# Residual add of the switched FFN on GpSimd, layer norm statistics alone on VectorE

**Trace summary.** How to read it: one execution, slowest core, us unless ns; L and a number is a source line. 1 busy time by engine, 2 the same in 40 slices (tenths; PEclk the granted TensorE clock), 3 DMA queues, 4 the chain that set the end, 5 groups by cost and what they waited for, 6 DMA issues and landing times. The chain is left out here.

```text
span 1680.6 us, 25868 instructions
## 1 busy us (share of the span) xinstructions
PE 1349.2 (80%) x8470; PEld 661.3 (39%) x8475; DVE 1117.5 (66%) x2072; ACT 823.3 (49%) x1724; POOL 257.6 (15%) x444
## 2 busy tenths in 40 slices
PE   5889926799999999999999978998964567557665
PEld 5556613112222222222222246776654363344535
DVE  5534467889999999999999655443436646214753
ACT  2122214288888888888888732332216122212512
POOL 0524414121012102300000000701440000000000
PEclk9999968689999999999999986999996788658678
DMA  7101121111222111112221019101120000000001
GB/s 224 37 28 46 46 78 15 14 22 25 27 26 26 25 25 24 24 25 27 26 26 16 5 34 261 54 1 33 47 61 25 11 4 7 0 0 2 1 10 51
DMA packets 50909, 60.51 MB, mean 36 GB/s; under 512 B 10928, under 2 KB 39312, under 8 KB 49520
## 3 DMA queue, kind: packets, MB, share of 16 engines
q1 hardware_dynamic: 46400, 50.07, 14.5%
q0 software_dynamic: 4352, 8.99, 1.6%
q10 hardware_dynamic: 48, 0.04, 0.0%
HBM read 32.00 MB, written 16.40 MB: 29 GB/s over the span
## 5 line engine op out<-in xcount | busy, mean ns | idle before, releaser
L1307 DVE TENSOR_REDUCE at_negm<-at_ps_s 128x1 f32<-128x1024 f32 x512 | 606.0, 1221 | 28.5 <-PE at_ps_s L1389 21.7
L1372 ACT ACTIVATE at_pT<-at_ps_p 128x512 f32<-128x512 f32 x1024 | 537.8, 602 | 94.4 <-PE at_ps_p L1402 90.4
L1389 PE MATMUL at_ps_s<-a_KT,a_QT 48*128 48x512 bf16 x1024 | 344.9, 396 | 5.6 <-DVE at_negm L1307 3.0
L1402 PE MATMUL at_ps_p<-a_QT,a_KT 50*128 50x512 bf16 x1024 | 319.2, 385 | 31.0 <-ACT at_pT L1372 25.1
L1423 PE MATMUL at_ps_o<-at_pT,a_vx 128*9 128x512 f32 x2048 | 268.4, 596 | 5.6 <-ACT at_oT L1360 5.6
L1402 PEld LDWEIGHTS at_ps_p<-a_QT,a_KT 50*128 50x128 bf16 x1024 | 76.8, 94 | 356.6 <-ACT at_pT L1372 327.0
L1389 PEld LDWEIGHTS at_ps_s<-a_KT,a_QT 48*128 48x128 bf16 x1024 | 75.1, 94 | 89.2 <-DVE at_negm L1307 70.6
L1276 POOL TENSOR_TENSOR at_mp<-at_negm,g_zero 128x16 bf16<-128x16 f32 x32 | 6.9, 215 | 582.4 <-DVE at_negm L1307 432.8
L2306 DVE RECIPROCAL sc_sq<-sc_sq 128x128 f32<-128x128 f32 (+11 forms) x27 | 20.3, 751 | 74.7 <-ACT sc_sq L2276 74.7
L841 DVE TENSOR_TENSOR fbx_gu<-fbx_ps_b,fbx_sg 128x352 f32<-128x352 f32 x36 | 18.9, 525 | 60.5 <-ACT fbx_sg L817 60.5
L841 DVE TENSOR_TENSOR fax_gu<-fax_ps_b,fax_sg 128x352 f32<-128x352 f32 x36 | 18.9, 525 | 60.0 <-ACT fax_sg L817 60.0
(11 more groups left out here) (451 smaller groups left out, 2249.4 us busy)
## 6 DMA issues: line engine op xcount, KB each, us to landing
g_xwgu<-xwgu SPq DMA_DIRECT2D x4, 1536.0 KB, 27.5
Hs<-fill SPq DMA_DIRECT2D x2, 2600.0 KB, 10.5
a_QT<-a_parts SPq DMA_DIRECT2D x64, 48.0 KB
a_KT<-a_parts SPq DMA_DIRECT2D x64, 48.0 KB
g_xwd<-xwd SPq DMA_DIRECT2D x4, 768.0 KB, 32.0
g_w<-w SPq DMA_DIRECT2D x2, 1232.0 KB, 14.8
fax_hs<-Hs SPq DMA_DIRECT2D x18, 130.0 KB
fbx_hs<-Hs SPq DMA_DIRECT2D x18, 130.0 KB, 2.2
```

Of the source, the lines that this page charges most:

```text
L1307: nc.vector.tensor_reduce(out=negm[:, u, at:at + 1], in_=ps_s[:, h, :], axis=AX.X, op=ALU.max, negate=True).then_inc(s_mx, 1)
L1372: nc.scalar.activation(pT[:, (PT_ * i + s) % 3 * 4 + n, :], ps_p[:, k % SLOTS, :], ACT.Exp, scale=SCALE).then_inc(s_e, 1)
L1389: mm = nc.tensor.matmul(ps_s[:, h, half * CW:(half + 1) * CW], QT[r, i % RING, t * P:(t + 1) * P], KT[r, i % RING, half * CW:(half + 1) * ...
L1402: nc.tensor.matmul(ps_p[:, k % SLOTS, :], KT[r, i % RING, s * P:(s + 1) * P], QT[r, i % RING, half * CW:(half + 1) * CW], start=True, stop ...
```

**Old kernel.**

| | us |
|---|---|
| Median of 3 runs | 1680.55 |
| Lowest, highest | 1678.57, 1684.62 |
| Profiled execution, its own time | 1682.68 |
| Its span in the profile | 1680.6 |
| PE busy (matmuls) | 1349.2 (80%) |
| DVE busy | 1117.5 (66%) |
| ACT busy | 823.3 (49%) |
| POOL busy | 257.6 (15%) |

**Computes.**

```python
def _swiglu(h, w1, w2, w3):
    return jax.nn.silu(h @ w1.T) * (h @ w3.T) @ w2.T
...
for e in range(n_experts):
    y = _swiglu(xf, ew1[e], ew2[e], ew3[e])
    w = jnp.where(sel == e, p, 0.0)
    switched = switched + w[:, None] * y
...
return 0.5 / total_weight * shared_out + switched / total_weight
```

**Modification.** GpSimd, which has just sent the signal that all rows are scattered, waits for each chunk and does its 128x512 add. VectorE waits for each add and takes the statistics of that chunk. The operations and their number stay the same. Both calls of the stage are changed.

```diff
@@ gpsimd, end of the stage
             nc.gpsimd.tensor_tensor(out=tick[:, :], in0=K["zero"][:, :], in1=K["zero"][:, :], op=ALU.add
                                     ).then_inc(s_all, 1)
+            for c in range(CHUNKS):
+                pool.wait_ge(s_ga[c], 16)
+                xc = X[:, c * CT:(c + 1) * CT, :]
+                nc.gpsimd.tensor_tensor(out=xc, in0=G[:, c * CT:(c + 1) * CT, :], in1=xc, op=ALU.add
+                                        ).then_inc(s_x, 1)
@@ vector, end of the stage
             for c in range(CHUNKS):
-                dve.wait_ge(s_ga[c], 16)
-                xc = X[:, c * CT:(c + 1) * CT, :]
-                nc.vector.tensor_tensor(out=xc, in0=G[:, c * CT:(c + 1) * CT, :], in1=xc, op=ALU.add).then_inc(s_x, 1)
-                if c:
-                    dve.wait_ge(s_x, c)
-                    stats.dve(nc, (c - 1) * CT, CT)
-            dve.wait_ge(s_x, CHUNKS)
-            stats.dve(nc, TILES - CT, CT)
+                dve.wait_ge(s_x, c + 1)
+                stats.dve(nc, c * CT, CT)
```

**Estimate beforehand.** VectorE's serial adds and statistics were taken to end both switched stages; running them beside GpSimd's adds was to save 3.4 and about 3.8 us, 7.2 us in all, giving 1673.5 us, between 1670 and 1681.

**After the run.** The edit hardly moved the run time (-0.27%).

| | us |
|---|---|
| Before, median of 17 runs | 1681.24 |
| After, median of 17 runs | 1676.75 (1675.20 to 1678.98) |
| After / before | 0.9973, 95% interval 0.9965 to 0.9980 |
| Profiled execution after, its own time | 1675.43 |
| Its span in the profile | 1673.3 |

The kernel is 4.5 us, or 0.27%, faster, between 3.4 and 5.9 us by the interval. The spans of the two profiled executions differ by 7.3 us, more than the medians do; the difference of two single executions is no measure of the change.

What follows compares the result with a forecast made beforehand.

Steps and rivals of the forecast that it cites:

- What bounds the kernel there: First switched stage: VectorE's adds and statistics in series, 1.78 us a chunk, set the end; last statistics end at 240.41 us.
- The pace of the two trains: Switched stages: GpSimd's adds at 1.2 us beside VectorE's statistics at 1.25 us, about 1.25 us a chunk instead of 1.78.
- The terms of 3.4 and 3.8 us: Gains at the ends of the first and second switched stages; the second's train a little longer as its loads land later.
- Nothing else changes: Ends of both switched stages: all engines wait there, so both gains count in full, 7.2 us together.
- The sum of 7.2 us: Whole kernel: the gains of the two switched stages, 3.4 and about 3.8 us, added.
- The strongest way to the other side: Switched stages: GpSimd's adds hold up bn_stats on VectorE, 4 us late in each, kernel 1688.5 us; thought less likely.
- An add slower than the subtraction: GpSimd's adds in the switched stages: 1.4 us each instead of 1.2 would halve the gain.
- The case to which it gave 0.65: Whole kernel: faster by over 0.3%, chance 0.65; within 0.3% had 0.22, slower 0.13.

**Why the prediction was right in its direction and generous in its size.**

The main cause of the measured gain is that two trains of work that VectorE did in series now run side by side. Before, a chunk took VectorE 1.77 us, its add and its statistics. Now GpSimd adds at a pace of 1.14 us and VectorE takes the statistics at 1.17 us beside it. Counted from SyncE's first load, the last statistics end 4.10 and 4.49 us earlier in the two switched stages. Of this, 1.44 and 1.45 us are given back to GpSimd's closing drain, the record with which an engine ends its part of a stage before it joins the barrier: it ends 3.03 us after GpSimd's last add, and VectorE waits for it. That leaves 5.7 us by the trace; 4.5 us were measured, with an interval of 3.4 to 5.9.

Point by point:

- **What bounds the kernel there.** The prediction said that VectorE's train of adds and statistics ends the stage. Right: the statistics' end moved by 4.10 and 4.49 us when the adds left it.
- **The pace of the two trains.** It took 1.2 us an add and 1.25 us a chunk of statistics. Each was a little too much: the adds follow each other every 1.14 us (each takes 1.18), the statistics every 1.17. The terms of 3.4 and 3.8 us for the two stages came out as 4.10 and 4.49. In the first stage the paces explain about 0.2 of the 0.7 us. The rest is that the prediction has GpSimd wait for the third chunk until 5.8 us after SyncE's first load; in the trace the third add starts at 5.3 us, right behind the second. The term for the second stage was given as about 3.8 us without a sum. The Trainium skill, GPSIMD Engine Reference, "Elementwise — side-by-side cycle accounting", compares a tensor_tensor add on the two engines and puts GpSimd at 1.96 times VectorE's time for 2048 elements; here at 512 elements it was 1181 against 657 ns, 1.80 times.
- **The step that failed** is "Nothing else changes: both gains stand at a stage end that all engines wait for". The prediction treated GpSimd as done when its last add is done. Its drain, hidden before with 15 us to spare, became the last to reach the barrier. In all eight traces taken of this kernel and its variants the next stage starts a nearly fixed time after the last closing drain, be it VectorE's or GpSimd's: 1.06 to 1.08 us after it in the first switched stage, 1.18 to 1.20 in the second, with one exception of 1.67. With the adds on VectorE as before and one 0.19 us operation on GpSimd behind the last statistics of each switched stage, the kernel took 1687.42 us against 1680.63. With a second drain put ahead of the adds, where GpSimd waits 3 us for its load anyway, the changed kernel took 1673.85 us against 1676.33, and the next stage started 1.11 us after the statistics again. The sum of 7.2 us lacked this term of -2.9 us, and its two terms were together 1.4 us too small; that the errors have opposite signs is luck.
- **The strongest way to the other side**, that statistics on VectorE are held up by GpSimd's adds as the scalings of the QKV stage are by its other work, did not happen. Four bn_stats took 0.84 to 0.87 us beside the adds, and as much without them. In the kernel before, four scalings took 3.09 us beside GpSimd and 1.11 us alone. The Trainium skill, SBUF — State Buffer, "Who interferes with whom", says that a VectorE instruction with at most one SBUF input and outside the two-port modes does not contend with GpSimd, and that tensor_scalar can enter such a mode; by that rule statistics outside those modes have nothing to fear. The trace agrees in that they kept their time. The four scalings alone, in the kernel before:

```profile
285.52 1.11 DVE L145 TENSOR_SCALAR qkv_h<-g_X,g_mv,qkv_rstd 128x128 f32<-128x128 f32 x4
```

- **An add slower than the subtraction** was the other doubt: 1.18 us against 1.16, no difference that matters.

With the time at 1676.75 us the range of 1670 to 1681 held for the wrong reason: it allowed for slow adds and for the spread of the runs, not for the drain. The case to which it gave 0.65, faster by over 0.3%, missed narrowly by the median: 0.27% falls within 0.3%, which had 0.22, and the interval of 0.20 to 0.35% leaves both open.

What stays open: 5.7 us by the two ends of stages against 4.5 by the medians is within the interval, near its edge. Stages that the change doesn't touch differ by about 1 us between two executions; attention took 692.70 us in the trace before and 691.71 after.

**What to carry to other kernels.**

When work moves to an engine that was idle at a stage's end, add what that engine needs after its last operation before it can join the barrier; read it from its drain's record in the trace of the kernel before, also where it is hidden. Here it stood there already: GpSimd's drain ended 3.03 us after its last operation, with 15 us of the stage to go. For GpSimd the price was 0.08 us for each indirect DMA since its last drain, paid only once its later work is done too. Where it has such a debt and a wait ahead of its last work, a drain in that wait pays nearly all of it there: the kernel became another 2.5 us faster, more than half of the change's own gain.

**What the hardware showed that was not expected.**

- GpSimd's drain takes a fixed sum for each indirect DMA (of 128 rows) issued since the last one, long after these have landed: it ended 0.16 us after the last operation with one, 1.06 with twelve, 3.03 with 36, and 0.05 to 0.08 with none. That is about 0.082 us each. With the twelve, their last packet had started 95 us before the drain ended.
- Moving one add of each switched stage back to VectorE made the ends of the two stages 1.45 us shorter and the kernel 1.8 us slower. In the one traced execution the scan's tree stage, a stage of the second layer that no edit touched, took 131.24 us instead of 127.81, with the granted clock at 0.68 instead of 0.72: it fell to 1.2 GHz 19.5 us after the stage's start and not 26.5, though TensorE had done the same in those 19.5 us of both kernels (85 matmuls, 16.1 us busy). In the six other traces the stage took 127.73 to 128.33 us. So a small edit elsewhere may cost more in such a stage than it earned; what sets it off was not tried.
